# Row transfers of a mixture-of-experts layer without bounds, with other waits and another loading order

**Profile.** How to read it: one execution, slowest core, us unless ns; L and a number is a source line. 1 busy time by engine, 2 the same in 40 slices (tenths; PEclk the granted TensorE clock), 3 DMA queues, 4 the chain that set the end, 5 groups by cost and what they waited for, 6 DMA issues and landing times. The chain is left out here.

```text
span 1014.6 us, 17699 instructions
## 1 busy us (share of the span) xinstructions
PE 708.1 (70%) x6542; PEld 566.9 (56%) x6587; DVE 549.2 (54%) x1652; ACT 313.5 (31%) x535; POOL 252.2 (25%) x258
## 2 busy tenths in 40 slices
PE   4858377858757786973156999999205763599995
PEld 2423265446436545842145999999204542599994
DVE  6896986799499679263501333333146675022221
ACT  1004143542444355432022444444003451111110
POOL 6003011120211111016762000000575626023222
PEclk9988779979887898597577999999756675699998
DMA  4981002340631358204947888887422204688760
GB/s 136 137 130 48 0 2 46 156 63 3 199 51 14 125 211 319 96 17 146 320 142 251 288 290 291 294 283 248 130 76 68 81 26 156 244 229 249 221 195 1
DMA packets 75561, 151.73 MB, mean 150 GB/s; under 512 B 12768, under 2 KB 36064, under 8 KB 72544
## 3 DMA queue, kind: packets, MB, share of 16 engines
q1 hardware_dynamic: 62064, 124.27, 39.7%
q0 software_dynamic: 10224, 21.12, 7.4%
q10 hardware_dynamic: 3200, 5.38, 1.6%
HBM read 91.01 MB, written 60.43 MB: 149 GB/s over the span
## 5 line engine op out<-in xcount | busy, mean ns | idle before, releaser
L1375 PE MATMUL scores<-wgu,zero 128*128 128x192 f32 x512 | 98.2, 337 | 3.7 <-DMA wd<-in_wd 3.7
L750 DVE TENSOR_REDUCE block_maxima<-scores 128x10 f32<-128x1280 f32 x64 | 92.3, 1486 | 7.7 <-PE scores L400 6.7
L1032 ACT ACTIVATE E<-scores 128x1280 f32<-128x1280 f32 x64 | 77.3, 1238 | 60.6 <-PE scores L411 32.4
L1476 DVE TENSOR_TENSOR gated_up<-gated,scores 128x192 f32<-128x192 f32 x64 | 22.7, 354 | 123.7 <-ACT gated L1517 123.7
L1375 PEld LDWEIGHTS scores<-wgu,zero 128*128 128x128 f32 x512 | 85.6, 197 | 3.9 <-DMA wd<-in_wd 3.9
L1815 PE MATMUL scores<-xgT,w 128*128 128x128 f32 x736 | 87.8, 278 | 0.0
L1815 PEld LDWEIGHTS scores<-xgT,w 128*128 128x128 f32 x736 | 86.0, 196 | 0.1
L1170 POOL TENSOR_SCALAR_AFFINE_SELECT E<-E 128x256 f32<-128x256 f32 x64 | 27.2, 449 | 205.8 <-ACT E L1032 205.7
L1508 ACT COPY zero<-misc 128x512 f32<-128x512 f32 x64 | 37.5, 586 | 98.3 <-PE misc L1368 98.3
L1392 PE MATMUL scores<-wd,gated_turned 96*128 96x256 f32 x256 | 67.0, 385 | 0.5 <-ACT gated_turned L1504 0.5
L2116 POOL DMA_INDIRECT gb<-expert_outputs,gather_slots x48 | 55.0, 1147 | 33.7 <-DVE X L1939 17.0
(11 more groups left out here) (295 smaller groups left out, 1500.4 us busy)
## 6 DMA issues: line engine op xcount, KB each, us to landing
w<-in_w SPq DMA_DIRECT2D x23, 1024.0 KB, 5.0
expert_rows<-zero SPq DMA_DIRECT2D x32, 512.0 KB, 6.2
xg<-expert_rows SPq DMA_DIRECT2D x64, 256.0 KB, 3.2
expert_outputs<-xnT SPq DMA_DIRECT2D x64, 256.0 KB, 3.0
wgu<-in_wgu SPq DMA_DIRECT2D x32, 384.0 KB, 3.6
rows_by_expert<-zero SPq DMA_DIRECT2D x21, 408.0 KB, 6.0
wd<-in_wd SPq DMA_DIRECT2D x32, 192.0 KB, 3.8
w<-in_w ACTq DMA_DIRECT2D x8, 512.0 KB, 10.3
```

The source lines that it names most:

```text
L750: nc.vector.tensor_reduce(bm[:, c, h, :], scores[:, slot, 0:WIDE].rearrange("p (a n) -> p a n", n=P), AX.X, ALU.max).then_inc(s_fd, 1)
L1032: nc.scalar.activation(to[:, h, :], scores[:, k % 2, 0:WIDE], ACT.Exp, scale=SCALE).then_inc(s_fa, 1)
L1375: ins = nc.tensor.matmul(scores[:, j % 2, t * 2 * F0:(t + 1) * 2 * F0], xgT[:, j % 2, k, t * P:(t + 1) * P], wgu[:, j // GE, j % GE, k, :] ...
```

**Timings so far.**

| | before |
|---|---|
| time, median of 3 | 1016.53 us (1013.16 to 1017.89) |
| profiled execution, its own time | 1016.34 us |
| its span in the trace | 1014.6 us |
| TensorE matmuls busy | 708.1 us (70%) |
| VectorE busy | 549.2 us (54%) |
| ScalarE busy | 313.5 us (31%) |
| GpSimd busy | 252.2 us (25%), 258 instructions |
| mean granted TensorE clock | 0.837 |

**Task.**

```python
logits = x @ gate_w.T
probs = jax.nn.softmax(logits, axis=-1)
scores, idx = jax.lax.top_k(probs, TOP_K)          # TOP_K = 8, E = 64
flat_e = idx.reshape(-1)
order = jnp.argsort(flat_e)
e_sorted = flat_e[order]
tok_sorted = order // TOP_K
s_sorted = scores.reshape(-1)[order]
counts = jnp.bincount(e_sorted, length=E)
starts = jnp.cumsum(counts) - counts
pos = jnp.arange(P) - starts[e_sorted]
valid = pos < C                                    # C = 256 rows for each expert
safe_pos = jnp.minimum(pos, C - 1)
xbuf = jnp.zeros((E, C, D)).at[e_sorted, pos].set(x[tok_sorted], mode='drop')
g = jnp.einsum('ecd,efd->ecf', xbuf, w_gate)       # f = 96
u = jnp.einsum('ecd,efd->ecf', xbuf, w_up)
y = jnp.einsum('ecf,edf->ecd', jax.nn.silu(g) * u, w_down)
y_pair = y[e_sorted, safe_pos] * (s_sorted * valid)[:, None]
out = jnp.zeros((N, D)).at[tok_sorted].add(y_pair)
...
# linear attention
kv_sum = jnp.cumsum(phi_k * v, axis=1)
context = (phi_q * kv_sum).reshape(B, L, D) * SCALE
```

**Modification.** The scatters and gathers carry no bounds; the slot of a dropped row is now 16384, one spare row behind the buffer, in place of 32768. GpSimd's waits for TensorE are gone, and every second transfer waits for a count of VectorE's slot tables. Ten scatters instead of 16 stand in the attention block. TensorE waits for the slot tables ahead of the experts, not for the weights of the choices. SyncE requests all four weight pairs ahead of the rows, and its first sixteen steps are written out in another order.

```diff
--- before.py
+++ after.py
@@ -37,10 +37,10 @@
 E1, F1, K1 = 8, 512, 2
 FT = F1 // P
 TL = N * K1 // P + E1 - 1
-BIG = 32768.0
+BIG = 16384.0
 LIN_AT = (0, 512, 256)
 LG = 1280
-EARLY = 16
+EARLY = 10
 NQ = 4
 GQ = (N // P // NQ) * 6
 W = N // NQ
@@ -100,15 +100,15 @@
         base0 = cf[:, 137:201]
         ones2 = cf[:, 201:265]
         NZ = E0 * CAP * D // (P * 1024)
-        xbuf = nc.dram_tensor("expert_rows", [E0 * CAP, D], F32, kind="Internal").ap()
+        xbuf = nc.dram_tensor("expert_rows", [E0 * CAP + 1, D], F32, kind="Internal").ap()
         ybuf = nc.dram_tensor("expert_outputs", [E0 * CAP, D], F32, kind="Internal").ap()
-        xb_v = xbuf.rearrange("(e n) d -> e n d", e=E0)
+        xb_v = xbuf[0:E0 * CAP].rearrange("(e n) d -> e n d", e=E0)
         yb_v = ybuf.rearrange("(e n) d -> e n d", e=E0)
         xs = nc.dram_tensor("rows_by_expert", [E1 * N + P, RW], F32, kind="Internal").ap()
         s_zf1, s_w1 = sem("sorted_rows_zeroed"), sem("ffn1_weights")
         TZ = (E1 * N + P) // P
         NZ1 = -(-TZ // 3)
-        xb_z = xbuf.rearrange("(z p n) d -> z p (n d)", z=NZ, p=P)
+        xb_z = xbuf[0:E0 * CAP].rearrange("(z p n) d -> z p (n d)", z=NZ, p=P)
 
         def chain(eng, s):
 
@@ -198,8 +198,7 @@
         def scatter(pool, k, t, rows):
             pool.indirect_dma_start(
                 out=xbuf, out_offset=bass.IndirectOffsetOnAxis(ap=isc[:, t, k:k + 1], axis=0),
-                in_=rows, in_offset=None, bounds_check=E0 * CAP - 1,
-                oob_is_err=False).then_inc(s_gb[k], 16)
+                in_=rows, in_offset=None).then_inc(s_gb[k], 16)
 
         with ExitStack() as att:
             def sba(name, shape, dt=F32):
@@ -1191,16 +1190,8 @@
                     pool.wait_ge(s_idx, 2)
                     pool.wait_ge(s_zf, 16 * NZ)
                     for g in range(EARLY):
-                        if g == 4:
-                            pool.wait_ge(s_us, 4 * UNITS)
-                        if g == 6:
-                            pool.wait_ge(s_o, 2 * UNITS - 1)
-                        if g == 8:
-                            pool.wait_ge(s_o, 2 * UNITS)
-                        if g == 9:
-                            pool.wait_ge(s_ot, 2 * UNITS)
-                        if g == 11:
-                            pool.wait_ge(s_tr, 10)
+                        if g % 2:
+                            pool.wait_ge(s_idx, 2)
                         scatter(pool, g // HT, g % HT, xn0[:, g % HT, :])
 
                 @block.sync
@@ -1357,7 +1348,7 @@
                             ins = nc.tensor.matmul(scores[:, 1, t * E0:(t + 1) * E0], triu if q == t else onesb,
                                                    selb[:, q, :], start=(q == 0), stop=(q == t))
                     ins.then_inc(s_rk, 1)
-                    pe.wait_ge(s_w8, 1)
+                    pe.wait_ge(s_idx, 4)
 
                     def turn(j, i):
 
@@ -1525,24 +1516,14 @@
                 @block.gpsimd
                 def _(pool):
                     for g in range(EARLY, HT * K0):
-                        if g == EARLY + 4:
-                            pool.wait_ge(s_tr, 12)
-                        if g == EARLY + 8:
-                            pool.wait_ge(s_lg, 2)
-                        if g == EARLY + 12:
-                            pool.wait_ge(s_rk, 2)
+                        if g % 2:
+                            pool.wait_ge(s_idx, 2)
                         scatter(pool, g // HT, g % HT, xn0[:, g % HT, :])
                     pool.wait_ge(s_idx, 4)
                     for k in range(K0):
                         for t in range(HT):
-                            if t == 0 and k > 5:
-                                pool.wait_ge(s_y0, k - 5)
-                            if t == 1 and k > 1:
-                                pool.wait_ge(s_t, k - 1)
-                            if t == 2 and k > 4:
-                                pool.wait_ge(s_th0, k - 4)
-                            if t == 3 and k > 2:
-                                pool.wait_ge(s_gu, k - 2)
+                            if t % 2:
+                                pool.wait_ge(s_idx, 4)
                             scatter(pool, k, HT + t, xn[:, t, :])
                     for j in range(NY):
                         pool.wait_ge(s_st[j], 16 * ((E0 - K0) // NY + (j == 0)))
@@ -1551,14 +1532,11 @@
                         if g == NT:
                             pool.wait_ge(s_st[1], 16 * ((E0 - K0) // NY + 1))
                         if g % 2:
-                            pool.wait_ge(s_gu, min(E0, E0 - 2 + g // 2))
-                        elif g:
-                            pool.wait_ge(s_y0, min(E0, E0 - 5 + g // 2))
+                            pool.wait_ge(s_idx, 4)
                         rows = (E0 - K0 + 1 + k) * CAP
                         pool.indirect_dma_start(
                             out=gb[:, g, :], out_offset=None, in_=ybuf[0:rows],
-                            in_offset=bass.IndirectOffsetOnAxis(ap=ig[:, t, k:k + 1], axis=0),
-                            bounds_check=rows - 1, oob_is_err=True).then_inc(s_gb[g], 16)
+                            in_offset=bass.IndirectOffsetOnAxis(ap=ig[:, t, k:k + 1], axis=0)).then_inc(s_gb[g], 16)
 
                 @block.sync
                 def _(sp):
@@ -1575,10 +1553,25 @@
                         sp.wait_ge(s_yv, e + 1)
                         sp.dma_start(yb_v[e].rearrange("(p t) d -> p t d", t=2), yb[:, j % NY]).then_inc(s_st[j % NY], 16)
 
-                    for w in range(NW - 1):
+                    for w in range(NW):
                         load_weights(w, w)
-                    for e in range(NB - GE):
+                    for e in range(NB):
+                        if e >= 5:
+                            store(e - 5, e - 5)
                         load_rows(e, e)
+                    store(NB - 5, NB - 5)
+                    for e in range(NB, 2 * NB - GE):
+                        sp.wait_ge(s_t, e - NB + 1)
+                        load_rows(e - NB, e)
+                        if e == NB + 1:
+                            sp.wait_ge(s_y0, GE)
+                            load_weights(0, NW)
+                        if e == NB + 3:
+                            store(4, 4)
+                            sp.wait_ge(s_y0, 2 * GE)
+                            load_weights(1, NW + 1)
+                        if e == NB + 4:
+                            store(5, 5)
 
                     def body(i, first, last):
                         for j in range(NB):
@@ -1595,7 +1588,10 @@
                             if not (first and j < 2):
                                 store((j - 2) % NB, e - 2)
 
-                    steps(sp.Fori, E0 // NB, body)
+                    body(1, False, False)
+                    with sp.Fori(2, E0 // NB - 1) as i:
+                        body(i, False, False)
+                    body(E0 // NB - 1, False, True)
                     store(NB - 2, E0 - 2)
                     store(NB - 1, E0 - 1)
                     for j in range(NY):
@@ -2101,22 +2097,12 @@
                 def _(pool):
                     for g in range(NG, NT * K0):
                         t, k = gather_at(g)
-                        q, r = divmod(g - NG, GQ)
                         pool.wait_ge(s_acc0, g - NG + 1)
-                        if r == 3 and q > 1:
-                            pool.wait_ge(s_oo, QT * (q - 1))
-                        if r == 4 and q:
-                            pool.wait_ge(s_tr, 12 + at_lin(q - 1) + 1)
-                        if r == 7 and q:
-                            pool.wait_ge(s_pr, 2 * q - 1)
-                        if r == 8 and q > 1:
-                            pool.wait_ge(s_tr, 12 + at_ffn(q - 2) + 1)
-                        if r == 10 and q:
-                            pool.wait_ge(s_pr, 2 * q)
+                        if g % 2:
+                            pool.wait_ge(s_idx, 4)
                         pool.indirect_dma_start(
                             out=gb[:, g % NG, :], out_offset=None, in_=ybuf,
-                            in_offset=bass.IndirectOffsetOnAxis(ap=ig[:, t, k:k + 1], axis=0),
-                            bounds_check=E0 * CAP - 1, oob_is_err=True).then_inc(s_gb[g % NG], 16)
+                            in_offset=bass.IndirectOffsetOnAxis(ap=ig[:, t, k:k + 1], axis=0)).then_inc(s_gb[g % NG], 16)
                     nc.gpsimd.memset(rows1[:, :, :, D:RW], 0.0).then_inc(s_tok, 1)
                     pool.wait_ge(s_gw, 32)
                     pool.wait_ge(s_tok, 1)
@@ -2131,8 +2117,7 @@
                             for t in range(GROUPS[x].start, GROUPS[x].stop):
                                 pool.indirect_dma_start(
                                     out=xs, out_offset=bass.IndirectOffsetOnAxis(ap=slots[:, k, t:t + 1], axis=0),
-                                    in_=rows1[:, k, t, :], in_offset=None, bounds_check=E1 * N - 1,
```

(2 more changed lines are left out.)

**Predicted.** GpSimd was taken to set the pace where the change acts. Scatters 5.5, weights 3 and gathers' waits 4 sum to 12.5 us; with some 3 us for bounds, 1016.5 less 15.5 gives 1001 us, range 986 to 1011.

**Outcome.** Run time went down by 2.5%.

| | before | after |
|---|---|---|
| time, median | 1017.04 us (4 runs, 1013.16 to 1017.89) | 990.50 us (4 runs, 990.23 to 991.10) |
| ratio, 95% interval | | 0.9747 (0.9721 to 0.9773) |
| profiled execution, its span | 1016.34 us, 1014.6 us | 990.41 us, 988.7 us |
| GpSimd busy | 252.2 us | 246.7 us |
| mean granted TensorE clock | 0.837 | 0.851 |

A forecast was written before the change was run, and what follows sets the result against it.

The forecast's parts named there:

- Scatters: Experts' rows on GpSimd: the 4.30 us pause before the transfer at 512.19 and about 1.3 us of smaller waits go, 5.5 us.
- Weights: Before expert 6's products: requesting the fourth weight pair before all rows takes 3 us off TensorE's 3.66 us wait.
- The earlier slot tables: Block boundary: with ten transfers ahead, VectorE no longer stands 9.01 us; its second slot tables come earlier, not the new limit.
- The gathers after the experts: After the experts: the second gather no longer pauses 2.24 us, within 4 us counted together with the linear stage's waits.
- The linear stage: Linear stage: the 2.93 us wait for TensorE and a like one behind it go, within 4 us for all gathers.
- The bounds: 64 scatters and 64 gathers: leaving out bounds saves 0.03 us each, some 3 us on the path.
- The strongest case for slower: About 110 transfers on the path: no bounds plus extra waits cost 0.15 us each, 16.5 us, giving about 1020; slower 0.05.

**Why the direction was right and the size was not.**

**What made the kernel faster.** The main cause is that GpSimd no longer waits for TensorE beside the linear attention. That stretch, from the first of its 48 gathers to the first scatter of the second mixture, shrank from 104.0 to 92.5 us, 11.5 of the 25.9 us between the two traces. With the five waits there put back alone it took 100.5 us and the kernel 999.9 us in place of 990.5. About 7 us of the 11.5 are the waits, some 1 us the bounds, and 3.5 us go with a higher clock of TensorE there. The rest is 5.8 us in the first mixture's scatters, 3.7 us at the first experts' weights, 3.1 us in the 16 gathers after the experts, and some 2 us in small shifts.

**Scatters: right size, half of the reason.** The prediction took 5.5 us from the pauses between the scatters; 5.8 us came. It put the pause of 4.3 us (4.0 over the usual gap of 0.3) down to a wait for TensorE's first turning that the change removes. With GpSimd's waits in the experts' block put back, only pauses of 0.8 and 0.6 us returned among the scatters. With these waits and 16 scatters in the attention block in place of ten, the pause returned with 4.06 us. It needed both: the wait, and a block that began so late that the DMA engines, busy for a share of 1.0 until 506 us, delivered expert 0's rows late. The early block alone removes it, as the first of these two runs shows; that dropping the wait alone would do so too was not run. The Trainium skill, "DMA: Bandwidth & Descriptors", section "Issuing engines are not separate DMA queues", says that transfers issued from different engines run on the same 16 DMA engines and interleave. The traces agree: while the weight loads of ScalarE and SyncE held the DMA engines at 405 to 417 GB/s, GpSimd's scatters landed late, and SyncE could ask for expert 0's rows only at 504.70 us, in place of 500.40 with the early block.

**Weights: right.** The prediction counted 3 us for requesting the fourth weight pair early; 3.7 us came. With the old order of loads alone put back, TensorE paused 3.64 us for the down weight again, and the stretch from the last scatter to expert 7's products went from 10.56 to 14.06 us.

**The earlier slot tables: right.** The prediction said that VectorE, earlier in the experts' block, would not become the new limit for the scatters. It entered the block 7.5 us earlier (466.67 for 474.18), and no scatter waited for it.

**The gathers after the experts: right.** Of 4 us for all the gathers' waits the prediction's row gave 2.2 to the second of these 16 gathers. With the waits of the experts' block put back, the 16 gathers took 21.5 us in place of 18.9, 2.6 us more.

**The linear stage: the step that failed.** That left some 2 us for the waits beside the linear attention, since "the adds on VectorE hold many later gathers". The traces show the opposite direction as well: VectorE stood 25.8 us for gathered rows before and 11.9 us after. The forecast counted two pauses, those that the profile puts down to TensorE (2.9 and 2.1 us). Four more, of 1.0 to 3.8 us, stood at gathers that waited for TensorE as well; the profile puts them down to VectorE, and they went with the waits. With these waits put back alone, four pauses of 2.7 to 4.2 us returned and spread the 48 gathers over 76.9 us in place of 64.3. VectorE stood 22.6 us for rows again, and the stretch was 8.0 us longer, 6.8 us of it before the last quarter's products, where some 2 us were forecast. That a pause came in each later quarter fits a loop, which the program's order suggests: a gather that waits for TensorE delays VectorE's adds, the adds delay its steps of the linear attention behind them, and these hold TensorE's next products, for which the next gather waits. No run cut this loop at one place alone. Another 3.5 us of the stretch, which the forecast didn't have, were still missing when waits and bounds were both put back (100.5 for 104.0 us). There the same products ran faster than before: 2.86 us for 4.90 and for 4.75, and 5.45 for 7.27. That they make the 3.5 us is argued from the traces; and with one trace of the kernel before, whether the change gave TensorE its higher clock or that execution happened to lack it stays open.

**The bounds: split wrong, total too high.** The prediction took 0.03 us off each of 128 transfers, 3 us on the path, and no row stood behind the figure. A gather became 0.07 us shorter (0.95 for 1.02) and a scatter of the first mixture not at all (0.97). With the bounds put back alone, the 16 gathers and the linear stretch grew by 0.98 and 0.87 us, 1.9 us in all. The strongest case for slower, that a transfer without bounds and with a wait at every second one costs more, didn't come about: the gap ahead of a transfer stayed at 0.30 us with the wait and without.

**The sum.** 1001 us was forecast and 990.5 measured, inside the range of 986 to 1011 but 10.5 us below the point. Of that, about 5 us are the waits for TensorE beside the linear attention (some 7 for 2) and 3.5 us go with its clock. Weights, scatters and the 16 gathers gave each a little more than forecast, the bounds 1.1 us less. The remainder are shifts of under 2 us, such as the 1.8 us by which the first gather followed expert 7's products sooner; no run takes these apart.

**What to carry to other kernels.**

Count the pauses of a wait at every place where the program has it, and not by the releaser that the profile names: here six pauses stood at such places, and two were put down to the engine waited for. Then ask how much of them reaches the end, from what the engine behind them lost: with the waits back the 48 gathers spread by 12.6 us, and the stretch grew by 8.0 us. When a pause has two conditions, undoing one of them may show nothing, and only undoing both brings it back. Work that stands ahead of a block boundary delays everything that the next block requests first, even if no engine misses it: six more scatters put the weight loads off by 8 us and expert 0's rows by 5.4 us.

**What the runs showed of the hardware.**

- Leaving out the bounds shortens an indirect gather of 128 rows from 1.02 to 0.95 us on GpSimd, and a scatter of the first mixture not at all (0.97 us); a scatter of the second mixture went from 0.99 to 0.97 us. The second of the 48 gathers took 4.84 us before and 4.45 us after, and 4.8 us again whenever the bounds were put back; why it is so long was not looked into. A wait that is already satisfied, ahead of every second transfer, leaves the gap at 0.30 us.
- The same 12 matmuls of the linear attention took 4.90 us before and 2.86 us in the traces with the change. Two windows of 20 us from the linear stretch, before, and then with GpSimd's waits for TensorE and the bounds both put back there (first figure behind the length: TensorE's busy time; last three columns: granted clock, DMA share, GB/s):

```profile
766.27:786.27 20.00, 11.41 (x35) 8.80 (x34) 13.35 (x34) 7.60 (x16) 12.11 (x12) 0.67 0.25 73
786.27:806.27 20.00, 12.56 (x47) 10.15 (x47) 14.31 (x36) 8.78 (x19) 12.10 (x12) 0.67 0.27 76
```

```profile
753.17:773.17 20.00, 11.48 (x40) 9.04 (x39) 13.11 (x34) 7.42 (x16) 11.20 (x12) 0.75 0.25 70
773.17:793.17 20.00, 11.18 (x50) 9.35 (x49) 15.71 (x39) 9.96 (x20) 12.52 (x13) 0.74 0.28 82
```

  The granted clock is 0.67 in the one and 0.75 and 0.74 in the other on average, a mixture of the levels of 1.2 and 2.4 GHz, though TensorE was busy for 11.4 and 12.6 us of the windows in the one and 11.5 and 11.2 us in the other. Over the 12 products of 4.90 us it is 0.57, mostly the lower level, and over those of 2.86 us 1.00, the upper. The Trainium skill, "TensorE: Matmul & The Clock Gate", section "What's actually happening", says that the gate goes by how busy the engine has been lately. These traces don't decide it: TensorE stood still for 6.7 to 8.1 us between two quarters in both runs, and why one got its clock back sooner stays open.
- Executions of one kernel differed by 7 and 8 us in two of the experiments, while the kernel after stayed within 0.9 us over four. A lower mean granted clock mostly goes with the longer ones: the kernel before took 1012.2 to 1014.0 us in seven executions at 0.836 to 0.845, and 1015.6 to 1018.8 us in seven at 0.832 to 0.837; with the bounds put back it took 993.7 and 995.0 us at 0.847 and 0.854, and 1000.4 and 1000.8 us at 0.841 and 0.843. Which is the cause of which was not looked into.
